# Attention scores in 64x64 array tiles: keys spread over four head blocks instead of eight

### What is the reference?

```python
q = apply_rope((query @ Wq.T + bq).reshape(b, l, H, HD).transpose(0, 2, 1, 3))
k = apply_rope((query @ Wk.T + bk).reshape(b, l, H, HD).transpose(0, 2, 1, 3))
scores = jnp.einsum('bhqd,bhkd->bhqk', q, k) / np.sqrt(HD)
scores = jnp.where(causal, -jnp.inf, scores)
attn = jax.nn.softmax(scores, axis=-1)
out = jnp.einsum('bhqk,bhkd->bhqd', attn, v)
```

### What was edited?

The 128 rows are treated as two halves of 64 rows, heads 0 to 3 and heads 4 to 7. VectorE spreads the keys over four blocks, not eight: block j holds, in the upper rows, the key masked to head j, and in the lower rows the key masked to head j + 4. The mask for this is the sum of two halves of the old one, made once. Each image's product becomes two products over 64 rows, one into bank 0 (heads 0 to 3) and one into bank 1 (heads 4 to 7). Heads 8 to 11 move to the right half of bank 0 and contract over 64 rows. The subtraction puts the heads back in order as it writes; the maxima stay in bank order. The mask products, maxima and subtractions cover as many columns as before.

```diff
+H4 = 64 // HD
...
+        own_head = sb("own_head", [P, H4])
...
                 if t == 0:
                     dve.wait_ge(s_cst, 16)
                     dve.wait_ge(s_set, 11)
+                    dve.tensor_tensor(own_head[:], const(C_M0)[:, 0:H4], const(C_M0)[:, H4:H0], ALU.add)
...
                 for i in range(2):
                     last = dve.tensor_tensor(
-                        kx0[:, t % 2, i, :].rearrange("p (n s) -> p n s", s=SEQ),
-                        bank[7][:, i * SEQ:(i + 1) * SEQ].unsqueeze(1).to_broadcast([P, H0, SEQ]),
-                        const(C_M0).unsqueeze(2).to_broadcast([P, H0, SEQ]), ALU.mult)
+                        kx0[:, t % 2, i, 0:H4 * SEQ].rearrange("p (n s) -> p n s", s=SEQ),
+                        bank[7][:, i * SEQ:(i + 1) * SEQ].unsqueeze(1).to_broadcast([P, H4, SEQ]),
+                        own_head[:].unsqueeze(2).to_broadcast([P, H4, SEQ]), ALU.mult)
...
-                out = ssub[:].rearrange("p (n s) -> p n s", s=SEQ)
-                dve.tensor_tensor(out[:, 0:H0, :], s0, m[:, 0:H0].unsqueeze(2).to_broadcast([P, H0, SEQ]), ALU.subtract)
-                dve.tensor_tensor(out[:, H0:HEADS, :], s1, m[:, H0:HEADS].unsqueeze(2).to_broadcast([P, H1, SEQ]),
+                out = ssub[:].rearrange("p (g n s) -> p g n s", g=3, s=SEQ)
+                dve.tensor_tensor(out[:, 0:3:2], s0.rearrange("p (g n) s -> p g n s", g=2),
+                                  m[:, 0:H0].rearrange("p (g n) -> p g n", g=2).unsqueeze(3)
+                                  .to_broadcast([P, 2, H4, SEQ]), ALU.subtract)
+                dve.tensor_tensor(out[:, 1], s1, m[:, H0:HEADS].unsqueeze(2).to_broadcast([P, H4, SEQ]),
                                   ALU.subtract).then_inc(sub_done, 1)
...
+                wide = H4 * SEQ
                 for i in range(2):
                     q = slice(64 * i, 64 * i + 64)
-                    mm(bank[0][q, :], qT[:, t % 2, 0, q], kx0[:, t % 2, i, :], start=False, stop=True,
-                       skip_group_check=True)
+                    for n in range(2):
+                        k = slice(64 * n, 64 * n + 64)
+                        mm(bank[n][q, 0:wide], qT[k, t % 2, 0, q], kx0[k, t % 2, i, 0:wide], start=False, stop=True,
+                           skip_group_check=True)
                 for i in range(2):
                     q = slice(64 * i, 64 * i + 64)
-                    last = mm(bank[1][q, 0:H1 * SEQ], qT[:, t % 2, 1, q], kx1[:, t % 2, i, :], start=False,
+                    last = mm(bank[0][q, wide:2 * wide], qT[0:D1, t % 2, 1, q], kx1[0:D1, t % 2, i, :], start=False,
                               stop=True, skip_group_check=True)
```

### What did one profiled run look like?

One profiled execution on the slowest core, in us unless ns is written; L12 is line 12 of the kernel. 1 busy time (PEld: TensorE's weight loads), 2 busy tenths in 40 slices (PEclk: granted clock), 3 DMA queues, 4 the chain that ended last, 5 costly groups with the idle time before them and its releaser, 6 DMA issues.

```text
span 211.6 us, 4125 instructions
## 1 busy us (share of the span) xinstructions
PE 193.0 (91%) x1464; PEld 121.7 (58%) x1464; DVE 120.9 (57%) x392; ACT 87.2 (41%) x215; POOL 41.2 (19%) x67
## 2 busy tenths in 40 slices
PE   7889997898595789999999999999999999999890
PEld 6767653576493343665665665665555546545490
DVE  0146998678856968653452462453896935235472
ACT  2113857463545344453453453353364356312200
POOL 8214410013671057500000000000000000003740
PEclk9999999999669999999999999999999999999999
DMA  6999999999123459999999999999999999311212
GB/s 194 292 402 408 438 364 444 410 417 318 39 76 111 154 190 332 408 391 430 434 404 441 418 412 445 286 373 411 424 410 416 424 415 404 92 45 29 60 48 76
DMA packets 19104, 64.97 MB, mean 307 GB/s; under 512 B 2227, under 2 KB 11409, under 8 KB 16910
## 3 DMA queue, kind: packets, MB, share of 16 engines
q1 hardware_dynamic: 17934, 63.34, 77.1%
q0 software_dynamic: 1152, 1.40, 2.3%
HBM read 59.20 MB, written 6.49 MB: 311 GB/s over the span
## 4 chain that ended last, share of the span: by engine, by line
PE 70%; DVE 15%; issue 5%; DMA 4%; SPq 2%; POOL 1%; ACT 1%; DVEq 0%; POOLq 0%
PE bank L1299 25%; PE bank L1286 8%; PE bank L1271 7%; PE bank L1315 7%; PE bank L1276 4%; DMA xp<-in_xp 4%; PE bank L1324 3%; PE bank L1040 2%; DVE prob L948 2%; PE bank L1168 1%; PE bank L1170 1%; PE bank L1096 1%; PE bank L1238 1%; DVE rsin L686 1%; PE bank L1359 1%
## 5 line engine op out<-in xcount | busy, mean ns | idle before, releaser
L1299 PE MATMUL bank<-ring,xp 128*64 128x512 f32 x256 | 60.1, 596 | 1.4 <-ACT xp L571 1.4
L1299 PEld LDWEIGHTS bank<-ring,xp 128*64 128x64 f32 x256 | 26.7, 137 | 22.0 <-issue 13.6
L797 DVE TENSOR_TENSOR xp<-bank,biases 128x512 f32<-128x512 f32 x32 | 22.0, 691 | 23.6 <-PE bank L1286 23.1
L451 POOL DMA_INDIRECT qk_area<-results_d,sl x8 | 8.1, 1015 | 108.0 <-issue 108.0
L877 DVE COPY wt<-bank 128x192 f32<-128x192 f32 x17 | 6.1, 358 | 33.3 <-PE bank L1324 30.6
L567 ACT ACTIVATE xp<-bank 128x512 f32<-128x512 f32 x16 | 9.6, 598 | 35.8 <-PE bank L1299 35.8
L1286 PE MATMUL bank<-cst,xp 128*128 128x128 f32 x128 | 20.1, 281 | 1.4 <-ACT xp L554 1.2
L1286 PEld LDWEIGHTS bank<-cst,xp 128*128 128x128 f32 x128 | 14.4, 140 | 9.1 <-issue 6.5
L1271 PE MATMUL bank<-ring,wt 128*64 128x256 f32 x128 | 17.3, 391 | 1.5 <-DVE xt L792 1.5
L571 ACT ACTIVATE xp<-xp 128x512 f32<-128x512 f32 x16 | 10.1, 630 | 19.4 <-DVE xp L797 19.4
L554 ACT ACTIVATE xp<-bank 128x256 f32<-128x256 f32 x32 | 10.5, 381 | 10.1 <-PE bank L1276 9.8
(11 more groups left out here) (227 smaller groups left out, 334.9 us busy)
## 6 DMA issues: line engine op xcount, KB each, us to landing
ring<-in_experts SPq DMA_DIRECT2D x16, 2048.0 KB, 12.8
ring<-in_experts SPq DMA_DIRECT2D x16, 768.0 KB, 13.2
ring<-in_experts SPq DMA_DIRECT2D x16, 352.0 KB, 9.1
slots_d<-blank SPq DMA_DIRECT2D x2, 1536.0 KB, 22.6
xp<-in_xp SPq DMA_DIRECT2D x4, 384.0 KB, 7.3
kx<-slots_d SPq DMA_DIRECT2D x16, 96.0 KB, 11.3
results_d<-wt SPq DMA_DIRECT2D x14, 96.0 KB, 7.8
ring<-in_experts SPq DMA_DIRECT2D x1, 1024.0 KB, 13.1
```

The source lines that it names most:

```text
L797: dve.tensor_tensor(out[:].rearrange("p (k s) -> p k s", s=CAP), bank_[:].rearrange("p (k s) -> p k s", s=CAP), pair_bias(pair, k).to_broa ...
L1299: last = mm(bank[2][q, :], h1T[:, k, q], ring[:, s, c:c + HID], start=k == 0, stop=k == HT - 1)
```

### How long did it take before?

| | before |
|---|---|
| three runs | 214.17, 216.02, 216.58 us; median 216.02 |
| profiled execution | 213.39 us, its span 211.6 us |
| TensorE matmul busy | 193.0 us (91%) |
| VectorE busy | 120.9 us (57%) |
| ScalarE busy | 87.2 us (41%) |
| chain that ended last | TensorE 70%, VectorE 15% |

### Did it help?

Run time went down by 1.2%.

| | before | after |
|---|---|---|
| four runs each, beside one another | median 215.09 us (214.10 to 216.58) | median 212.01 us (211.55 to 212.96) |
| ratio | | 0.988, 95% interval 0.983 to 0.993 |
| profiled execution | 213.39 us, span 211.6 | 211.55 us, span 209.6 |
| again, 29 and 12 runs | median 215.55 us (213.43 to 218.38) | median 213.53 us (212.25 to 215.96), ratio 0.9915, interval 0.988 to 0.995 |

The kernel became about 1% faster. The two profiled spans differ by 2.0 us. The medians of four differ by 3.1 us, those of the longer series by 2.0 us.

A forecast was written before the change was run, and what follows sets the result against it. VectorE was taken to bound the score stage up to 36 us, then VectorE and TensorE in turns; gains of 1.0, 0.5, 0.4 and 0.4 minus small overlaps made about 1.9, so 216.0 less 1.9 is 214.1 us, range 212.6 to 216.3.

The forecast's parts named there:

- The size, 1.9 us of the stage: Score stage of four token tiles: VectorE and TensorE savings together let output projection start about 1.9 us earlier.
- The spread of the keys over head blocks: VectorE, score stage: halving the columns of the two key spreads saves some 0.5 us a tile, from 1.28 us.
- The products, 0.4 us a tile in the last two tiles: TensorE, score stage: upper-row products as eight 256-column instructions take 0.64 us, not 1.01, about 0.4 us less a tile.
- The split between the parts: Score stage: roughly 1.0 us by the second tile's scores, third tile 0.5 on spread and 0.4 on products, fourth 0.4.
- small overlaps: Fourth tile of the score stage: an unsized deduction from its 0.4 us gain.
- The mask addition: One small addition before the first tile's rotation, costing about 0.2 us off the chain.
- The shift reaches the end: After output projection: norm, choice, dispatch and TensorE-bound experts move along, so the 1.9 us should reach the end.
- The clock as the way to a slower kernel: Score and value products: fewer TensorE columns bring the lower clock forward, adding 2 to 3 us, about 217.5; slower 0.09.
- the level from which the 1.9 us were taken: Whole kernel: a time before the change of 216.0 us, giving 214.1 us after it.

### Why was the prediction right in the size of the gain and wrong in its level and range?

The forecast was 216.0 less 1.9, so 214.1 us, with a range of 212.6 to 216.3 us. The kernel took 212.01 us in its first four runs, 2.1 us less and below the range, and 213.53 us in twelve further ones.

The main cause of the outcome: the score stage is 2.0 us shorter, by less VectorE work on the keys and by shorter products on TensorE. From the start of the third tile's query and key product to the start of output projection the kernel before takes 20.65 us and the changed one 18.63. With the products alone changed it took 19.34 us. With the spread alone, the products brought back to their old cost by products of zeros, it took 19.90 us, and with both costs paid back in the new layout 20.65 us.

- **The size, 1.9 us of the stage: right.** Measured 2.02 in the stretch. The profiled spans, 211.6 and 209.6 us, differ by the same, and so do the medians of the longer series, 215.55 and 213.53 us.
- **The spread of the keys over head blocks, forecast to save 0.5 us in each of the first three tiles: right in what the instructions cost, too high in what comes through.** The pair of instructions fell from 1.28 to 0.75 us, 0.53 less. With the spread alone changed, the three spreads ahead of the third tile's products brought 0.75 us of their 1.6. The fourth brought nothing, as the forecast had it, since VectorE then waited 1.38 us for TensorE instead of 0.85. Most of the loss lies in the rotations (the rotary positions) of the third and fourth tile, 0.37 and 0.23 us. A rotation needs a cosine multiply of GpSimd, which starts only after TensorE's query and key product of that tile, and VectorE's own multiply is stretched beside it: 0.35 us where it runs alone, up to 1.16 us where it meets GpSimd's. It ended 0.21 or 0.22 us after GpSimd's in both rotations with the old spread and in both with the new. The Trainium skill, "SBUF — State Buffer", Who interferes with whom, says that a VectorE instruction with two SBUF inputs contends with a GpSimd one that reads SBUF. These rows agree, 1.16 against 0.35 us.
- **The products, 0.4 us a tile in the last two tiles: right there, and something ahead of them.** The chain fell from 1.01 to 0.59 us for the products of heads 0 to 7. The last two turns, from the third tile's products to output projection, gave 0.87 us together, for which the forecast had 0.8. Ahead of them the products alone gave 0.44 us, because the first tile's stand ahead of the fourth tile's query and key product on TensorE, and so of GpSimd's multiply.
- **The split between the parts: off, in a way that cancelled, which was luck.** Up to the third tile's products the forecast had 1.5 us and the trace shows 1.15. Its terms, 1.0, 0.5, 0.4 and 0.4, add up to 2.3 us, and it then took 0.4 off the whole for "small overlaps" in the last turn, which did not occur. The total held at 2.0.
- **The mask addition, forecast at 0.2 us off the chain: wrong in its cost, right in that the chain does not show it.** It met GpSimd's cosine multiply of the first tile and took 0.96 us for four columns. The multiply behind it took 0.35 us instead of the 1.15 of before, since GpSimd was nearly done by then, and the first tile's sum started at 18.64 us instead of 18.60.
- **The shift reaches the end: right.** From output projection to the experts' first product it took 22.09 us before and 22.17 after, and from there to the end of the span 146.38 and 146.34 us.
- **The clock as the way to a slower kernel: did not happen.** Fewer columns on TensorE in the score stage did not bring the low clock into it. The clock stays full to 52 us, is at its lower level (the granted 0.50, 1.2 GHz) between 54 and 58 us, and is full again from 60 us. Before, much the same clocks stood in stretches two microseconds later (0.70 between 54 and 56 us and 0.60 between 60 and 62, against 0.73 and 0.57 two earlier), so the low stretch moved ahead with the work and kept its length. The price of this way was also wrongly added: 2 to 3 us more than the forecast 214.1 is 216.1 to 217.1 us, not 217.5.
- **The step that failed: the level from which the 1.9 us were taken, and the width set around it.** The forecast started at 216.0, the median of three runs that lay 2.4 us apart, and set the low end 1.5 us under the result of that sum. A fourth run beside the changed kernel took 214.10 us and brought the median to 215.09, which is 0.9 of the 2.1 us. The profiled execution alone had taken 213.39 us, and 29 further runs of the kernel before lie between 213.43 and 218.38 us, median 215.55. The size of the gain was short by 0.1 us. The remaining 1.1 us are in the difference of the first medians and have no counterpart in the trace; the longer series did not show them, and its interval of 0.988 to 0.995 does not exclude a part of them. They came with a high clock: the changed kernel's first four executions had a mean granted clock of 0.978, its twelve further ones 0.970, and the kernel before was some 1.5 us shorter at 0.976 and 0.977 than at 0.968 to 0.971. How the clock falls in one execution and the next was not foreseen in the range; that it accounts for all of the 1.1 us is not shown.

### What carries over to other kernels?

Where two engines take turns, cost each engine's saving by tile and by who waits, and look one step further for the third engine that stands behind both: ahead of the last two turns GpSimd's multiply decided how much of either came through. Splitting a product with half-empty masks into two row halves of the array halves the columns of each copy and of each instruction, and the instructions, twice as many, took 0.59 us where they had taken 1.01. It pays where the product ends last, here 0.43 us a turn, and where it stands ahead of another engine's input, here 0.44 us. Before forecasting a change of 1%, set the level and the width of the range by the spread of the runs, not by the median of three, and compare the granted clock of the executions.

### What was not expected of the hardware?

- Products of 128 rows between products of 64 rows were dearer than either. With two products of 128 rows by 64 columns of the array, over 256 columns, put between the 64x64 ones, the chain took 0.59, 0.58 and 0.60 us; with 64x64 ones in their place it took 0.59, 0.42 and 0.45 us. In the kernel before, two products of the 128-row form behind others of that form took 0.46 us. The Trainium skill, "TensorEngine Tiling (Array Packing)", Key Properties, says that changing the tiling mode drains TensorE. The 0.16 and 0.15 us agree with that; no run separates it from other causes.
- The same kernel has spans of 209.6 and 212.7 us, and nearly all of the difference lies in the first 18 us. In the longer one the transfer of the second tile's input ended later, so that TensorE was nearly idle from 8 to 12 us (busy 0.92 us) and started that tile at 11.08 instead of 9.10 us. The granted clock fell to its lower level, the tile's patch embedding took 3.77 instead of 2.22 us, and the first query and key product started at 17.65 instead of 14.80 us. A stretch nearly as idle did not always bring the drop: in the kernel with the 128-row products added TensorE was busy for 1.31 us between 8 and 12 us, and the clock stayed full to 52 us. In the kernel with the products alone changed, the clock also fell a second time after the score stage, in slice 13 of its page (counted from 0), some 70 to 75 us, and its experts took 147.96 instead of 146.3 us:

```profile
PEclk9999999999559699999999999999999999999999
```

What decides whether these drops come in an execution was not tried.
